# Seventeen fewer placeholder matmuls ahead of TensorE's first real work, and the second normalisation applied by ScalarE instead of VectorE

### Which function is being tuned?

```python
x = x + attention(layernorm(x))      # Wq, Wk, Wv, Wo with biases; softmax over 64 keys around the query
x = x + moe(layernorm(x))

def layernorm(x, eps=1e-5):
    return (x - mean(x)) / sqrt(var(x) + eps)

def moe(tokens):
    probs = softmax(tokens @ router_w.T + router_b)
    top_p, top_i = top_k(probs, 6)
    gate = top_p / (sum(top_p) + 1e-10), scattered to 16 columns
    return sum_e(tokens @ expert_w[e] * gate[:, e]) / sum(gate) + 1e-10 * sum(top_p)
```

### What was edited?

1. In TensorE's list, three `F` ahead of `B` and the fourteen `F` between `B` and `T` are gone, and `T` 0 and `T` 1 now stand ahead of `B`. Ten `F` are left ahead of `T` 0. What follows is the same series as before, with the `F` renumbered (37 in all, where there were 54).
2. `XN` moves from VectorE's list to ScalarE's. VectorE computed (x - mean) * rstd. ScalarE now computes rstd * x + shift, where VectorE makes -mean right behind the statistics and GpSimd multiplies it by rstd, right behind its computation of rstd. In ScalarE's list each `XN` stands directly ahead of its `X2T`.

```diff
 ACT_ORDER = [
-    ... ("MT", 5), ("PH", 4), ("ST", 5), ("X2T", 0),
+    ... ("MT", 5), ("PH", 4), ("ST", 5), ("XN", 0), ("X2T", 0),
...
-    ("X2T", 1), ("M", 4), ... ("M", 8), ("M", 9), ("X2T", 2), ("M", 10),
-    ("RE", 2), ("OT", 3), ("M", 12), ("M", 16), ("X2T", 3), ("M", 17), ...
+    ("XN", 1), ("X2T", 1), ("M", 4), ... ("M", 8), ("M", 9), ("XN", 2), ("X2T", 2), ("M", 10),
+    ("RE", 2), ("OT", 3), ("M", 12), ("M", 16), ("XN", 3), ("X2T", 3), ("M", 17), ...
 DVE_ORDER = [
-    ("PL", 3), ("XN", 0), ("PL", 4), ("PV", 3), ("X2T", 0), ...
+    ("PL", 3), ("PL", 4), ("PV", 3), ("X2T", 0), ...
-    ("S", 7), ("PD", 4), ("XN", 1), ("E", 14), ...
+    ("S", 7), ("PD", 4), ("E", 14), ...
-    ("WA", 2), ("PL", 6), ("XN", 2), ("PL", 7), ...
+    ("WA", 2), ("PL", 6), ("PL", 7), ...
-    ("XN", 3), ("M", 15), ("X2T", 3), ...
+    ("M", 15), ("X2T", 3), ...
 PE_ORDER = [
-    ("F", 0), ..., ("F", 12), ("B", 0),
-    ("B", 1), ("F", 13), ("F", 14), ..., ("F", 26), ("T", 0), ("T", 1), ("F", 27), ("Q", 0), ("KV", 0), ("T", 2), ("F", 28), ...
+    ("F", 0), ..., ("F", 9), ("T", 0), ("T", 1), ("B", 0), ("B", 1),
+    ("F", 10), ("Q", 0), ("KV", 0), ("T", 2), ("F", 11), ...
@@ GpSimd, kind == "WA"
                     nc.gpsimd.tensor_tensor(rstd2[:, k % 2:k % 2 + 1], ve2[:, k % 2:k % 2 + 1], expo[:, 0:1], ALU.pow).then_inc(ln2_rstd, 1)
+                    pool.wait_ge(ln2_less, k + 1)
+                    pool.wait_ge(ln2_rstd, k + 1)
+                    nc.gpsimd.tensor_tensor(shift2[:, k % 2:k % 2 + 1], less2[:, k % 2:k % 2 + 1], rstd2[:, k % 2:k % 2 + 1], ALU.mult).then_inc(ln2_shift, 1)
@@ ScalarE
+                if kind == "XN":
+                    act.wait_ge(ln2_shift, k + 1)
+                    if k >= 2:
+                        wait_full(act, ("X2T", k - 2))
+                    nc.scalar.activation(xn2[:, k % 2, :], x1[:, k, :], ACT.Identity, scale=rstd2[:, k % 2:k % 2 + 1],
+                                         bias=shift2[:, k % 2:k % 2 + 1]).then_inc(xn2_ready, 1)
@@ VectorE
                     nc.vector.bn_aggr(mv2[:, k % 2, :], st2[:, k % 2, :]).then_inc(ln2_mv, 1)
-                if kind == "XN":
-                    dve.wait_ge(ln2_rstd, k + 1)
+                    dve.wait_ge(ln2_mv, k + 1)
                     if k >= 2:
-                        wait_full(dve, ("X2T", k - 2))
-                    nc.vector.tensor_scalar(xn2[:, k % 2, :], x1[:, k, :], mv2[:, k % 2, 0:1], rstd2[:, k % 2:k % 2 + 1],
-                                            ALU.subtract, ALU.mult).then_inc(xn2_ready, 1)
+                        dve.wait_ge(ln2_shift, k - 1)
+                    nc.vector.tensor_reduce(less2[:, k % 2:k % 2 + 1], mv2[:, k % 2, 0:1], AX.X, ALU.add, negate=True).then_inc(ln2_less, 1)
```

More of the change, by code:

```diff
@@ L239, in build @@
         rstd2 = sb("rstd2", [P, 2], F32)
+        less2, shift2 = sb("less2", [P, 2], F32), sb("shift2", [P, 2], F32)
         xn2 = sb("xn2", [P, 2, DIM], F32)
@@ L283, in build @@
         ln2_stat, ln2_mv, ln2_ve, ln2_rstd = sem("ln2_stat"), sem("ln2_mv"), sem("ln2_ve"), sem("ln2_rstd")
+        ln2_less, ln2_shift = sem("ln2_less"), sem("ln2_shift")
         xn2_ready, x2_high = sem("xn2_ready"), sem("x2_high")
```

### Where does the old version spend its time?

How to read it: one execution, slowest core, us unless ns; L and a number is a source line. 1 busy time by engine, 2 the same in 40 slices (tenths; PEclk the granted TensorE clock), 3 DMA queues, 4 the chain that set the end, 5 groups by cost and what they waited for, 6 DMA issues and landing times.

```text
span 113.1 us, 2471 instructions; the slowest of 8 cores (111.4 to 113.1 us)
## 1 busy us (share of the span) xinstructions
PE 101.3 (90%) x902; PEld 68.9 (61%) x902; DVE 79.4 (70%) x209; ACT 56.4 (50%) x108; POOL 51.1 (45%) x71
## 2 busy tenths in 40 slices
PE   1999899996979888899699999899999999998970
PEld 0344665443536455577477887677777877685850
DVE  0580577799699999879999688788875266803271
ACT  4810259487989775984744239941303332062200
POOL 6830132832067409668178704853450446016530
PEclk9999999999999999999999999999999999999999
DMA  2999014589564041660000001000000000010001
GB/s 69 226 246 300 23 46 103 181 226 245 188 172 156 0 127 67 183 188 0 6 0 3 0 0 52 3 0 0 0 0 29 24 0 0 0 46 0 0 0 46
DMA packets 5071, 8.36 MB, mean 74 GB/s; under 512 B 514, under 2 KB 3650, under 8 KB 5058
## 3 DMA queue, kind: packets, MB, share of 16 engines
q1 hardware_dynamic: 5056, 8.20, 25.4%
q10 hardware_dynamic: 4, 0.02, 0.1%
HBM read 6.11 MB, written 0.52 MB: 59 GB/s over the span
## 4 chain that ended last, share of the span: by engine, by line
PE 57%; DVE 22%; issue 7%; ACT 7%; POOL 4%; DVEq 0%; POOLq 0%; ACTq 0%
PE shared_ps L973 30%; PE shared_ps L804 10%; PE st_ps L822 3%; ACT prob_h L557 2%; DVE negmax L704 2%; DVE we_l L693 2%; DVE o L730 2%; PE shared_ps L933 2%; DVE rk L681 2%; DVE s_ps L698 1%; ACT prob L551 1%; DVE xn L782 1%; PE shared_ps L851 1%; PE s_ps L877 1%; DVE xn L749 1%
## 5 line engine op out<-in xcount | busy, mean ns | idle before, releaser
L973 PE MATMUL shared_ps<-we_h,x_h 128*128 128x512 f32 x62 | 26.1, 421 | 0.5 <-ACT rq L586 0.4
L973 PE MATMUL shared_ps<-we_h,x_l 128*128 128x512 f32 x62 | 24.5, 395 | 0.0
L973 PE MATMUL shared_ps<-we_l,x_h 128*128 128x512 f32 x62 | 24.5, 395 | 0.0
L804 PE MATMUL shared_ps<-ident 128*128 128x512 bf16 x54 | 17.6, 441 | 3.1 <-POOL ident L406 2.3
L586 ACT ACTIVATE rq<-shared_ps,gate 128x256 f32<-128x256 f32 x28 | 11.7, 470 | 11.1 <-PE shared_ps L973 6.8
L465 POOL TENSOR_TENSOR prob_l<-prob,prob_h 128x512 f16<-128x512 f32 x8 | 10.3, 1286 | 14.7 <-ACT prob_h L557 14.7
L782 DVE SCALAR_TENSOR_TENSOR xn<-shared_ps,gate,xn 128x256 f32<-128x256 f32 x24 | 11.6, 484 | 5.5 <-PE shared_ps L973 4.6
L481 POOL TENSOR_TENSOR vT<-vT,rq 128x512 f32<-128x512 f32 x8 | 10.3, 1286 | 10.4 <-ACT rq L586 10.3
L973 PEld LDWEIGHTS shared_ps<-we_h,x_h 128*128 128x128 f32 x62 | 11.6, 187 | 4.5 <-ACT rq L586 0.9
L461 POOL TENSOR_TENSOR we_l<-we_raw,we_h 128x512 fp32r<-128x512 f32 x8 | 10.6, 1340 | 7.5 <-ACT we_h L537 7.5
L973 PEld LDWEIGHTS shared_ps<-we_h,x_l 128*128 128x128 f32 x62 | 11.6, 187 | 2.8
(11 more groups left out here) (141 smaller groups left out, 179.2 us busy)
## 6 DMA issues: line engine op xcount, KB each, us to landing
we_raw<-ew SPq DMA_DIRECT2D x8, 512.0 KB, 4.1
qst<-qp SPq DMA_DIRECT2D x6, 192.0 KB, 3.3
x<-x_in SPq DMA_DIRECT2D x1, 512.0 KB, 3.7
out<-rk SPq DMA_DIRECT2D x4, 128.0 KB, 1.8
xh<-x_in SPq DMA_DIRECT2D x3, 128.0 KB, 3.8
qst<-qp SPq DMA_DIRECT2D x6, 64.0 KB, 2.0
wq<-wq_in SPq DMA_DIRECT2D x1, 257.0 KB, 3.7
wkv<-wkv_in SPq DMA_DIRECT2D x1, 256.0 KB, 4.9
```

The costliest lines, as they stand in the source:

```text
L804: nc.tensor.matmul(idle.rearrange("p (a n) -> p a n", a=2), unit[:, 0:P], unit.rearrange("p (a n) -> p a n", a=1).broadcast_to([P, 2, 2 * ...
L973: last = nc.tensor.matmul(e_ps[:, k % 2, :], x[:, c, rows], w[:, 2 * g:2 * g + 2, c, :], start=(n == 0), stop=(n == len(parts) - 1))
```

### How long did it take before?

| | before |
|---|---|
| time, median of 3 | 114.48 us (114.47 to 114.65) |
| profiled execution, its own time | 114.83 us |
| span of the slowest core in it | 113.1 us (cores: 111.4 to 113.1) |
| PE busy | 101.3 us (90%) |
| DVE busy | 79.4 us (70%) |
| ACT busy | 56.4 us (50%) |
| POOL busy | 51.1 us (45%) |
| chain that ended last | PE 57%, DVE 22%, issue 7%, ACT 7%, POOL 4% |

### Faster or slower?

The edit cost 5.5% of the run time.

The changed kernel is slower. It took 121.91 us (median of 6, 120.24 to 123.91) against 114.62 us for the kernel before in the same series (median of 6, 114.47 to 115.87). The medians differ by 7.3 us, which is 6.4%; even the quickest execution of the changed kernel is 4.4 us above the slowest of the kernel before. The ratio on record is 1.055, with a 95% interval of 1.0498 to 1.0602; of the changed kernel it rests on the executions of 120.78 and 121.20 us alone. The prediction was 113.8 us with a range of 111.6 to 115.8.

The account below looks back on a forecast made before the run. TensorE's own list was taken to set the pace where the change acts first. The sum -3.4 + 0.6 + 0.8 - 0.4 + 0.6 + 1.6 - 0.5 = -0.7 us gave 113.8 us, range 111.6 to 115.8.

Parts of the forecast that it names:

- the shorter beginning gives 3.4 us: Start of TensorE's list: first transposition near 8.1 us instead of 11.89, Q near 9.5 instead of 12.93, gaining 3.4 us.
- the lower clock takes 0.6 us of it back: Projections after TensorE's idle time may run at the lower clock; Q alone grows by up to 1.1 us, 0.6 allowed.
- The strongest way to the other side: Clock stays low well into attention, costing 2 us more, and ScalarE delays stand in full: 115.8 us; slower 0.29.
- ScalarE's pass costs 2.1 us in all: Second normalisation's last step on ScalarE: +0.8, -0.4, +0.6 and +1.6 us for tiles 0 to 3, less 0.5 for VectorE's relief.
- 0.5 us back for VectorE: VectorE's relief outside the four tiles' passes was to return 0.5 us.
- The place in the list: Tile 2's pass waits for ScalarE's other work, 0.6 us lost; tile 3's stands behind a gate pass, 1.6 lost.
- For tile 0: Second normalisation: ScalarE itself is on the chain at 47.55 us; its pass and the transposition behind it add 0.8 us.
- The sign of tile 1: Second normalisation of tile 1: VectorE is relieved of 0.4 us on the chain, counted as a gain.

### Why was the prediction wrong?

**The main cause.** The kernel became 6.4% slower by the medians (121.91 us against 114.62; the ratio above is 1.055) because TensorE ran at its lower clock for 3.4 us and more where it had not before, on seven of eight cores, and because it waited for ScalarE's pass, the last step of the second normalisation. The quiet core shows the second alone: core 1, whose clock stayed high from the first transposition on, went from 112.0 to 113.6 us, a gain of 2.5 us at the beginning and a loss of 4.1 us at four waits. Core 2, which sets the time, went from 113.1 to 119.5 us, 4.8 us more than that; these are the late rise of its clock, which left 0.5 us of the gain (2.0 lost), a stall with a stretch of 3.4 us at half clock behind it (1.8), and one of 6.8 us (1.4), less some 0.5 us that the wait for tile 1 cost core 1 and hardly core 2. The forecast for the sum was -0.7 us, and core 2 shows +6.4. Of the 7.1 us between them 4.2 are the clock and the stall (4.8 for 0.6), 2.0 the waits for ScalarE (4.1 for 2.1), and 0.9 a gain that was put too high (2.5 for 3.4).

That the idle time ahead of the first transposition costs the clock at the beginning was shown by filling it. With the shorter beginning alone, without any move to ScalarE, cores had 110.5 to 115.3 us. With four more placeholders, which fill that time, undisturbed cores (those not at a mean of about 0.84) had 109.3 to 109.8. With four matmuls of 8 columns in their place, as many instructions and hardly any work, the clock was low at the beginning again on seven of eight cores. The one that kept it had 109.4 us, three that were low for 3.4 us had 110.9 to 111.2, and three whose clock rose only at 14 to 15 us had 112.4 to 112.6. In the three traces with ten placeholders, 14 of 24 cores got the higher clock between 5.1 and 6.9 us and all lost it at 8.5 to 10.3; four got it at 7.0 to 7.4 and kept it; six got it only at 14.4 to 15.1. In the two traces with fourteen, all 16 got it by 8.3 us and none fell to the lower level before 33 us.

**That the shorter beginning gives 3.4 us: right in kind, 0.7 to 0.9 us too large.** The first transposition of core 1 started at 7.78, near the 8.1 forecast, 3.0 us earlier than on that core before, and Q 2.45 us earlier. I read the distance on the slowest core alone, whose clock had risen only near 8 us; on core 1 it had risen at 6, more of the placeholders had run at the quick rate, and Q had begun at 11.86, not 12.93, so there was less to gain. With the clock kept, undisturbed cores became 2.7 us shorter.

**That the lower clock takes 0.6 us of it back: this is the step that failed.** The mechanism was named and the sign was right, and so was the time of the rise on the slowest core before: up to 7.38 us its placeholders started about 0.43 us apart, from 8.86 on about 0.22, at a granted clock of 1.00. But I priced one short stay at the lower clock, in Q and no further, where it was 4.8 us on the core that sets the time. What happened is threefold. On two cores the clock rose only near 15 us, and Q took 1.91 us for 1.05. On five cores it rose at 5 to 7 us, while the placeholders still ran, and fell to 0.50 at 9 to 10 us, after TensorE had idled for 1.2 to 1.8 us ahead of the first transposition. And the clock of core 2 fell twice in the middle of the kernel, 1.5 us behind a stall of 1.6 us and within a wait of 1.3 us for ScalarE. Since the cores' losses differ from one execution to the next and the slowest of 8 counts, the time is that of the worst, not of the mean: executions of the same changed kernel spread over 120.24 to 123.91 us, where the kernel before spread over 114.47 to 115.87. The strongest way to the other side that I gave, 115.8 us, had both ingredients and was too small by the same step: it let the clock be late once, for 2 us, and it kept the 2.1 us for ScalarE.

**That ScalarE's pass costs 2.1 us in all: too small by half.** For the four tiles I had forecast +0.8, -0.4, +0.6 and +1.6, and 0.5 us back for VectorE. Core 1 shows +1.2, +0.6, +0.5 and +1.9, and nothing back; the move alone made undisturbed cores 3.8 us longer. The place in the list was read rightly for tiles 2 and 3. For tile 0 the pass of 0.50 us, the transposition and ScalarE's read of it now follow one another on the chain, behind an exponential of 1.02 us, and that came to 1.2 us in place of 0.8. The sign of tile 1 was wrong: the pass, written as relief for VectorE, stood behind two gate passes of ScalarE, and the first of them waited for GpSimd's sum of 1.29 us, so the transposition waited 0.8 us on ScalarE where it had followed at once on VectorE. VectorE's busy time fell by only 0.8 us (79.4 to 78.6), and its share of the chain was 22% before, against 57% for TensorE, so little of it could come back.

**What of it is the engine and what the list.** With the same pass placed ahead of the exponential for tile 0, ahead of two gate passes for tile 2 and ahead of one for tile 3, undisturbed cores went from 116.1 to 113.3 us, against 112.3 before. So 2.8 of the 3.8 us are the place in ScalarE's list, and 1.0 us is left for the longer way through GpSimd and ScalarE and for tile 1, whose place was not changed; the two were not told apart.

**The stall that nothing in the diff announces.** With 17 placeholders fewer, seven of eight cores stalled for 0.7 to 1.6 us inside the products `PV` of unit 1, with no engine to wait for; in the kernel before none did there. Over all eight traces, 22 of 64 cores show it. In all 22 it stands between the 330th and the 331st matmul of TensorE's list, also where four matmuls more stand ahead of the products: it keeps its number in the list, not its place in the work. In the kernel before this number falls into the scores just ahead of those products, and there one core stalled for 0.85 us, one matmul further on:

```profile
35.38 0.22 PE L877 MATMUL s_ps<-kst,qst 96*32 96x96 bf16 x2 [0.85 <-issue]
```

In the 22 cores the stall ends 2.2 to 2.5 us after a packet of 16 KB on the queue of instructions began; in the other 42 that packet began 2.5 us or more ahead of the products. On core 2 of the shorter beginning alone it is the only such packet between 33 and 37 us:

```profile
q8 instruction: 1, 0.02, 1.5%
```

Four matmuls of 8 columns, put far ahead of the place, took the stall from eight cores to one and the lower clock in the middle of the kernel from two cores to none, in one trace each. From these packets I would guess that TensorE's own instructions arrive too late at one place in its list; no run isolated that. Why the whole change with 14 placeholders stalled on four cores while the same list without ScalarE's pass stalled on two stays open. The stall by itself cost nothing on core 1 of the changed kernel, which had it for 1.0 us and had caught up by the next output transposition. It cost where the clock fell behind it.

**When the clock rose.** Behind the same ten placeholders of the changed kernel the clock of one core rose at 7.4 us and stayed high, that of five rose at 5 to 7 us and fell again at 9 to 10, and that of two stayed low until 15 us. So the rises lie 2 us apart on six cores and almost 10 us apart on all eight. In all eight traces no core rose within its first six placeholders, which took 0.61 to 0.64 us each; 58 of 64 rose between 5.0 and 8.3 us, and six, all behind ten placeholders, between 14.4 and 15.1.

### What carries over to other kernels?

Work that computes nothing can be what holds TensorE's clock: before taking it out, look at how long TensorE will then wait, on every core and not only the slowest, and fill the wait up to the first real instruction (here four more placeholders took undisturbed cores from between 110.5 and 115.3 us to 109.3 to 109.8). It is no guarantee: the quickest execution with them was only 0.7 us ahead of the kernel before, as one core lost some clock in it. A step moved to another engine goes to the place in that engine's list where its input is ready, not to the place just ahead of its reader; here that was worth 2.8 of 3.8 us. When only some cores get longer, compare the cores of one trace first: the core that kept its clock gives the price of the change without it.

### What did the runs show of the hardware that I had not expected?

- The granted clock of a stretch does not show the time ahead of the first rise. On core 0 of the changed kernel the placeholder at 10.15 took 0.61 us and the one at 15.91 took 0.38, and yet the mean clock of that core is given as 1.000. Durations of one known matmul are the safer gauge.
- The clock can fall in the middle of a kernel in which TensorE is busy for 87% of the span: a stall of 1.6 us (core 2 at 36 us) was ahead of one fall, another came within a wait of 1.3 us for ScalarE, and the low stretches in the middle lasted from 3.4 to 10 us over the four traces that have them. Other cores had the same waits and kept their clock.
- With nothing but its number in TensorE's list to mark it, one place stalled the engine for 0.7 to 1.8 us on 22 of 64 cores, and four small matmuls far ahead of it changed on how many.
- The shorter beginning alone made one core fast (110.5 us) and one slow (115.3) in the same execution, with the same program.
